# Self-attention: a head's row minima transposed by one eight-column product, laid out as two rows by a transfer

**Profile.** One profiled execution on the slowest core, in us unless ns is written; L12 is line 12 of the kernel. 1 busy time (PEld: TensorE's weight loads), 2 busy tenths in 40 slices (PEclk: granted clock), 3 DMA queues, 4 the chain that ended last, 5 costly groups with the idle time before them and its releaser, 6 DMA issues. The chain is left out here.

```text
span 1484.9 us, 25133 instructions
## 1 busy us (share of the span) xinstructions
PE 1324.0 (89%) x7857; PEld 1179.5 (79%) x7857; DVE 889.7 (60%) x2585; ACT 720.9 (49%) x1335; POOL 268.8 (18%) x318
## 2 busy tenths in 40 slices
PE   5799999999599999989998828777899999999997
PEld 3688888888487987877976827666699999999997
DVE  5813434343447758848747776488466676666664
ACT  2211111111146546446536513421488888888885
POOL 0044242411321000300000042144100101111011
PEclk9999999999779999999999958978999999999999
DMA  6000000000200000000000030000423233233310
GB/s 182 0 29 29 1 28 7 21 0 0 91 1 0 1 0 1 1 0 0 0 0 0 1 108 1 0 1 0 96 65 74 66 78 71 68 70 77 72 47 15
DMA packets 39361, 48.55 MB, mean 33 GB/s; under 512 B 5494, under 2 KB 23420, under 8 KB 39036
## 3 DMA queue, kind: packets, MB, share of 16 engines
q1 hardware_dynamic: 39292, 47.69, 12.7%
HBM read 18.31 MB, written 4.19 MB: 15 GB/s over the span
## 5 line engine op out<-in xcount | busy, mean ns | idle before, releaser
L1861 PEld LDWEIGHTS t_banks<-t_v,t_prob 128*128 128x128 f32 x2048 | 268.2, 192 | 21.4
L1861 PE MATMUL t_banks<-t_v,t_prob 128*128 128x66 f32 x2048 | 256.3, 268 | 0.0
L1747 DVE CUSTOM_DVE_ANT_0 t_masked<-t_banks,t_mask 128x512 f32<-128x512 f32 x256 | 176.3, 690 | 90.2 <-PE t_banks L1831 89.2
L891 ACT ACTIVATE d_gates<-d_banks,d_gate_bias 128x256 f32<-128x256 f32 (+2 forms) x312 | 157.9, 565 | 23.0 <-PE d_banks L98 20.7
L1676 ACT ACTIVATE t_prob<-t_banks 128x512 f32<-128x512 f32 x256 | 152.7, 596 | 18.0 <-PE t_banks L1848 14.3
L1681 ACT COPY t_banks<-t_mask_t 128x512 f32<-128x512 f32 x256 | 151.1, 590 | 9.2 <-PE t_banks L1904 1.1
L96 PE MATMUL d_banks<-d_h_split,d_wih_split 128*128 128x256 f32 (+2 forms) x312 | 107.3, 344 | 33.4 <-DVE d_h_split L946 27.0
L1848 PE MATMUL t_banks<-t_stack 98*128 98x512 f32 x256 | 117.2, 458 | 0.0
L98 PE MATMUL d_banks<-d_h_split,d_wih_split 128*128 128x256 f32 (+2 forms) x312 | 104.9, 336 | 0.0
L97 PE MATMUL d_banks<-d_h_split,d_wih_split 128*128 128x256 f32 (+2 forms) x312 | 104.8, 336 | 0.0
L1831 PE MATMUL t_banks<-t_stack 96*128 96x512 f32 x256 | 101.6, 399 | 0.0
(11 more groups left out here) (353 smaller groups left out, 3324.0 us busy)
## 6 DMA issues: line engine op xcount, KB each, us to landing
t_stack<-t_qk SPq DMA_DIRECT2D x192, 128.0 KB, 2.4
x_all<-in_x SPq DMA_DIRECT2D x16, 256.0 KB, 5.5
xt<-in_xT SPq DMA_DIRECT2D x16, 256.0 KB, 2.6
out<-x_all SPq DMA_DIRECT2D x16, 256.0 KB, 2.3
s_adjt<-in_adjT SPq DMA_DIRECT2D x1, 1024.0 KB, 5.2
s_adj<-in_adj SPq DMA_DIRECT2D x1, 1024.0 KB, 7.9
d_at<-in_adjT SPq DMA_DIRECT2D x1, 1024.0 KB, 5.4
d_wih<-in_WihT SPq DMA_DIRECT2D x1, 1024.0 KB, 4.9
```

What stands on the lines that cost most here:

```text
L891: act.activation(gates[:, k % 2, GATE[gate], 0:columns(k)], ps[:, n % RING, 0:columns(k)], ACT.Tanh, bias=gate_b[:, p - 1, GATE[gate]:GATE ...
L1747: dve.tensor_tensor_reduce(masked[:, t % 2], ps[:, S + t % 2], mask[:, c], 1.0, -BIG, ALU.add, ALU.min, low[:, m % 4, c:c + 1]).then_inc(m ...
L1861: last = pe.matmul(ps[:, O + m % 2, 2 * q * (DH + 1):2 * (q + 1) * (DH + 1)], prob[:, m % 4, c, q * P:(q + 1) * P], v_w[:, j, c, two:two + ...
```

**Timings so far.**

| what | value |
|---|---|
| the profiled execution | 1486.77 us, span 1484.9 us |
| TensorE busy, whole span | 1324.0 us (89%) |
| TensorE busy from 1200 to 1350 us | 150.00 of 150.00 us, granted clock 1.00 |
| VectorE, ScalarE busy in the same stretch | 101.32 us, 132.94 us |
| line 1838, the four turning products | x256, mean 229 ns |
| line 1708, ScalarE's copy of the two rows | x64, mean 573 ns |
| lines 1753 and 1755, the split, VectorE | x64 each, mean 166 and 164 ns |
| line 1621, the transfers of the stack, issue to landing | median 2.4 us |

**Reference program.**

```python
qkv = (h @ W).reshape(Bn, Nn, 3, H, HEAD_DIM).transpose(2, 0, 3, 1, 4)
q, k, v = (qkv[0], qkv[1], qkv[2])
mask = jnp.where(adj == 0, -jnp.inf, 0.0)
scores = jnp.einsum('bhid,bhjd->bhij', q, k) / np.sqrt(HEAD_DIM) + mask
attn = jax.nn.softmax(scores, axis=-1)
out = jnp.einsum('bhij,bhjd->bhid', attn, v)
```

**Patch.** The eight columns (high parts of the four chunks, then the low parts) become the weights of one product, which gives eight rows of 128. ScalarE copies them to a buffer, and two transfers lay them out as two rows of 512 on partitions 96 and 97; TensorE waits for these transfers in front of a head's turned scores. The product moves from the end of slot 1 of each four to the start of slot 0, ScalarE's copy from slot 2 to slot 0, VectorE's split from slot 0, behind its masking, to slot 3 of the four before, ahead of its masking. The plain scores run nine slots ahead in place of eight.

```diff
--- before.py
+++ after.py
@@ -1561,7 +1561,8 @@
         v_w = sb("t_v", [P, BODY, C, HEADS, DH + 1])
         masked = sb("t_masked", [P, 2, N])
         low = sb("t_low", [P, 4, C])
-        low_s = sb("t_low_split", [P, 2, C, 2], F32R)
+        low_s = sb("t_low_split", [P, 2, 2, C], F32R)
+        low_rows = sb("t_low_rows", [2 * C, 4, P], F32R)
         prob = sb("t_prob", [P, 4, C, N])
         recip = sb("t_recip", [P, 2, C])
         o_all = sb("t_o_all", [P, BODY, C, D])
@@ -1573,13 +1574,14 @@
         qk_ready, qk_hi, qk_lo = (count(n, 2 * BODY) for n in ("qk_ready", "qk_hi", "qk_lo"))
         v_ready, v_done = (count(n, BODY) for n in ("v_ready", "v_done"))
         stacked = [count(f"stacked{m}", 16 * 3) for m in range(BHD)]
+        row_in = [count(f"row_in{m}", 16 * 2) for m in range(BHD)]
         s_ready, masked_done, seeded, t_ready, exp_done = (count(n, BT) for n in (
             "s_ready", "masked_done", "seeded", "t_ready", "exp_done"))
         low_hi, low_lo, row_ready, row_done, o_ready, rec_done, o_done = (count(n, BHD) for n in (
             "low_hi", "low_lo", "row_ready", "row_done", "o_ready", "rec_done", "o_done"))
         filled, identity, primed, stored = sem("t_filled"), sem("t_identity"), sem("t_primed"), sem("t_stored")
         BODIES = BATCH // BODY
-        AHEAD = 2 * C
+        AHEAD = 2 * C + 1
         TAIL = 14
 
         def run(eng, prologue, slot):
@@ -1603,6 +1605,10 @@
 
             wait(eng, stacked[m % BHD], g, 48 * (m // BHD) + 47)
 
+        def wait_row(eng, g, m):
+
+            wait(eng, row_in[m % BHD], g, 32 * (m // BHD) + 31)
+
         def slots_of_batch(t, table):
 
             return [(what, t // TILES + ahead) for at, ahead, what in table if t % TILES == at]
@@ -1621,12 +1627,23 @@
                     sp.dma_start(f(stack[r * DH:(r + 1) * DH, n % BODY, h]), f(qk[rows, n % BODY, pick])
                                  ).then_inc(stacked[m % BHD].sem, 16)
 
+            def row_to_stack(g, m):
+
+                wait_apart(sp, row_done, g, m)
+                wait_apart(sp, t_ready, g, C * (m - BHD + 1) - 1)
+                for i in range(2):
+                    sp.dma_start(f(stack[96 + i:97 + i, m // HEADS % BODY, m % HEADS, 0]).rearrange("a (c q) -> a c q", c=C),
+                                 f(low_rows[i * C:(i + 1) * C, m % 4])).then_inc(row_in[m % BHD].sem, 16)
+
             def start():
-                credit(sp, *stacked)
+                credit(sp, *stacked, *row_in)
                 for m in range(BHD):
                     restack(0, m)
+                row_to_stack(0, 0)
 
             def slot(g, t, inside):
+                if t % C == 0 and inside(t // C + 1, C):
+                    row_to_stack(g, t // C + 1)
                 if t % C == C - 1 and inside(t // C + BHD, C):
                     restack(g, t // C + BHD)
                 if t % TILES == 13 and inside((t - 29) // TILES, TILES):
@@ -1704,8 +1721,8 @@
             def row(g, m):
 
                 wait(act, row_ready, g, m)
-                wait(act, t_ready, g, C * (m - BHD + 1) - 1)
-                act.copy(stack[96:98, m // HEADS % BODY, m % HEADS, 0], ps[0:2, R]).then_inc(row_done.sem, 1)
+                wait_row(act, g, m - 4)
+                act.copy(low_rows[:, m % 4], ps[0:2 * C, R, m % 4 * P:(m % 4 + 1) * P]).then_inc(row_done.sem, 1)
 
             def start():
                 credit(act, exp_done, seeded, xt_hi, qk_hi, v_done, row_done)
@@ -1730,7 +1747,7 @@
                     exponent(g, t)
                 if inside(t + 2):
                     seed(g, t + 2)
-                if t % C == 2 and inside(t // C + 1, C):
+                if t % C == 0 and inside(t // C + 1, C):
                     row(g, t // C + 1)
                 for what, n in slots_of_batch(t, ((8, 1, v_copy), (10, 3, turned_x), (12, 3, q_high), (14, 3, k_high))):
                     if inside(n, TILES):
@@ -1750,9 +1767,9 @@
             def split_low(g, m):
                 wait(dve, masked_done, g, C * m + C - 1)
                 wait(dve, row_ready, g, m - 2)
-                dve.tensor_copy(low_s[:, m % 2, :, 0], low[:, m % 4]).then_inc(low_hi.sem, 1)
+                dve.tensor_copy(low_s[:, m % 2, 0], low[:, m % 4]).then_inc(low_hi.sem, 1)
                 wait(dve, low_hi, g, m)
-                dve.tensor_tensor(low_s[:, m % 2, :, 1], low[:, m % 4], f(low_s[:, m % 2, :, 0]), ALU.subtract
+                dve.tensor_tensor(low_s[:, m % 2, 1], low[:, m % 4], f(low_s[:, m % 2, 0]), ALU.subtract
                                   ).then_inc(low_lo.sem, 1)
 
             def turned_x(g, n):
@@ -1790,12 +1807,14 @@
                 mask_scores(0, 6)
                 k_low(0, 2)
                 mask_scores(0, 7)
+                split_low(0, 1)
+                mask_scores(0, 8)
 
             def slot(g, t, inside):
+                if t % C == C - 1 and inside(t // C + 2, C):
+                    split_low(g, t // C + 2)
                 if inside(t + AHEAD):
                     mask_scores(g, t + AHEAD)
-                if t % C == 0 and inside(t // C + 1, C):
-                    split_low(g, t // C + 1)
                 if t % C == 1 and inside((t - 9) // C, C):
                     m = (t - 9) // C
                     j, h = m // HEADS % BODY, m % HEADS
@@ -1833,16 +1852,15 @@
 
             def low_row(g, m):
                 wait(pe, low_lo, g, m)
-                wait(pe, row_done, g, m - 1)
-                for c in range(C):
-                    last = pe.matmul(ps[0:2, R, c * P:(c + 1) * P], low_s[:, m % 2, c], ident_r[:], start=True, stop=True)
-                last.then_inc(row_ready.sem, 1)
+                wait(pe, row_done, g, m - 4)
+                pe.matmul(ps[0:2 * C, R, m % 4 * P:(m % 4 + 1) * P], low_s[:, m % 2].rearrange("p i c -> p (i c)"), ident_r[:],
+                          start=True, stop=True).then_inc(row_ready.sem, 1)
 
             def turned_scores(g, t):
 
                 m, c = t // C, t % C
                 if c == 0:
-                    wait(pe, row_done, g, m)
+                    wait_row(pe, g, m)
                 wait(pe, seeded, g, t)
                 j, h = m // HEADS % BODY, m % HEADS
                 pe.matmul(ps[:, T + t % 2], stack[:, j, h, 1, c * P:(c + 1) * P], stack[:, j, h, 0],
@@ -1934,8 +1952,11 @@
                 keep_clock(3)
                 pe.wait_ge(filled, 2)
                 scores(0, 7)
+                scores(0, 8)
 
             def slot(g, t, inside):
+                if t % C == 0 and inside(t // C + 1, C):
+                    low_row(g, t // C + 1)
                 if inside(t):
                     turned_scores(g, t)
                 if isinstance(g, int) and g == 0 and t < C + 2:
@@ -1944,8 +1965,6 @@
                     scores(g, t + AHEAD)
                 if inside((t - 5) // C, C):
                     output(g, (t - 5) // C, (t - 5) % C)
-                if t % C == 1 and inside(t // C + 1, C):
-                    low_row(g, t // C + 1)
                 for what, n in slots_of_batch(t, ((8, 1, v), (10, 3, turn_x), (12, 3, q), (14, 3, k))):
                     if inside(n, TILES):
                         if what is v:
```

**After the run.** The kernel now needs 0.58% more time.

The changed kernel takes 1498.13 us (median of 11 runs, 1494.53 to 1502.59) against 1491.07 us for the kernel before (11 runs). The ratio is 1.0058, 95% interval 1.004 to 1.0077: slower by 0.4 to 0.8%, about 6 to 11 us. The profiled execution has a span of 1493.0 us against 1484.9 us, at the same mean granted clock of 0.948.

The account below looks back on a forecast made before the run. The prediction took TensorE to bound the stage; 11 us saved by the single product, 17 us of added waits and 1 us at the start summed to +7 us, about 1499 us, range 1481 to 1507.

Parts of the forecast that it names:

- Where the time is bound: Attention stage, 1200 to 1350 us: TensorE busy in all 150 us at full clock, so its work or waits add directly.
- The gain of the single product: Turning products on TensorE: three of four fall away, 0.17 us a head over 64 heads, 11 us less.
- The waits: Slots 12 and 16 of thirteen batches: TensorE waits some 0.65 us each for VectorE's split, 17 us more.
- The transfers in the running batches: Row's transfers, issued some 2 us into the slot, should land about 1 us before the next head needs them.
- The start: Start of the stage: the first row queues behind eight stack transfers, perhaps 1 us more.
- The sum: Whole kernel: -11 + 17 + 1 = +7 us, about 1499 us; slower by over 0.5% given 0.38.
- The other side: Rival: split in time as VectorE and ScalarE run further ahead; 11 us less, 1481 us; faster by over 0.5%: 0.27.

**Why the prediction was right, and where it was not.**

The main cause of the longer time: in 13 of the 16 batches TensorE waits twice for VectorE's split of the row minima, and that costs 1.35 us a batch, some 17 us, more than the 11 us that the single product gives. With the product moved from the start to the end of its slot and nothing else changed, a batch went from 26.50 to 25.15 us and the kernel from 1498.13 to 1478.54 us.

- Where the time is bound. The prediction took TensorE as the bound, busy for all of 150 us at full clock, so that each saved or waited microsecond counts. That held: of the 8.1 us between the two spans, 7.5 us lie in this stage.
- The gain of the single product, forecast as three times 0.057 us, 0.17 us a head, 11 us in all. With the waits removed a batch took 0.70 us less than in the kernel before, 0.175 us a head, 11.2 us over 64 heads: the step held. The whole kernel gained less, since its start stayed 1.9 us longer and its first batch gained nothing (26.56 against 25.91 us): the profiled spans, at one clock, are 1476.5 and 1484.9 us, 8.4 us apart. That the medians are 11.9 us apart (1478.54 against 1490.45 us, ratio 0.9938, interval 0.9915 to 0.9961) and so look like the forecast is luck. The Trainium skill, "TensorE: Matmul & The Clock Gate", section "Back-to-back issue gap", gives about 56 ns as the isolated gap between products of 128 columns at full clock, and about 81 ns for a sustained stream of weight loads and such products. The trace agrees with the first: four products, each behind a weight load of two columns, took 57 ns each from load to load.
- The waits. The forecast followed the chain of one batch, from the transposes of x over ScalarE's copy and VectorE's low part to the split, and the same for K four slots later: 0.65 us each time, 1.3 us a batch, 17 us in all. Measured were slots longer by 0.70 and 0.75 us than in the kernel before, of which the product itself is some 0.09 us, and 1.35 us a batch. Two separate moves, of TensorE's product to the end of its slot and of VectorE's split ahead of the low part, each removed them (1478.54 and 1483.22 us), so it is the order of split and low part that costs. With the old four products and no transfers, but at the new places, the kernel took 1507.29 us: the loss belongs to the moves, not to the product.
- The transfers in the running batches. Forecast: about 1 us of slack. TensorE waited for them in none of the heads but the very first; in one head looked at, the last bytes moved by 1263.75 us, 1.3 us before the weight load that needed them.
- The start. The forecast gave it perhaps 1 us, for the first row's transfers queued behind eight stack transfers. They did queue: ScalarE had the row ready at 1061.85 us, and its transfers were issued at 1066.10 us, behind the last of the stack transfers. But the step was mis-sized, and a second cause was missing: the start is 1.9 us longer, and two delays that end nearly together share it. TensorE now needs the split of the second head before its first turned scores and waits 1.25 us for it, and right behind that 0.2 us more for the first row's transfers. Either alone leaves the start as long: with the moves but no transfers the start was 1.9 us longer than before, and with the product at the end of its slot, so that the split came in time, TensorE waited 1.6 us for the transfers and the start was again some 1.9 us longer.
- The sum. Forecast +7 us; measured 7.1 us by the medians and 8.1 us by the spans at one clock. Of the 8.1 us, 5.6 us lie from the first to the last turned scores, where the forecast had 6 us, 1.9 us in the start, where it had 1 us, and 0.5 us ahead of the stage, where the program is the same. The last three batches prepare no x, Q and K, so they only gain (0.68 us, 0.68 us and 1.16 us); the sum had allowed for it.
- The other side. The prediction's rival was that the split gets through in time because VectorE and ScalarE run further ahead than the rows of before show. They did not: in the two slots of each of the 13 batches the split came too late.
- The product at the old places, an expectation from after the result, was wrong in size: for the new product and its transfers with every step back in its old slot I expected 70 to 90 us more, and one execution took 315 us more (1805.45 us). The waits were priced, the clock was not: the granted clock fell from 1.00 to 0.50 after the first waits for transfers of 1.8 to 2.9 us a head, and was at 0.5 to 0.6 to the end; where it had risen again, it fell with the next waits. With seven idle products in each of those waits the clock stayed at 1.00 and the time was 1594.15 us (one execution, on another chip). The Trainium skill, "TensorE: Matmul & The Clock Gate", section "HAM oscillation — how this bites in real kernels", describes a kernel that is re-throttled by waiting 3 to 5 us for transfers between its bursts of products; the two runs agree in kind, with 0.50 and 1.00 granted, but the waits here were shorter than that kernel's. The waits of the changed kernel itself, recorded with 0.36 and 0.44 us, left the clock at 1.00.

**What to carry to other kernels.**

When a small step moves earlier on the engine that sets the time, look at what stands right ahead of it on the engine that feeds it, in the worst slot and not on average: VectorE was busy for 60% of the span, and a 0.36 us split behind one 0.69 us instruction still cost TensorE 17 us. A consumer placed at the end of its slot, or a producer placed ahead of an instruction that itself waits for another engine, kept the gain here. Where two new delays end together, taking away one of them gives nothing back, as at the start of this stage. Price a new recurring wait on TensorE twice, once as time and once for what it may do to the granted clock.

**What the runs showed that I had not expected.**

The clock: with the new product and its transfers at the old places, waits of 1.8 to 2.9 us a head, in a TensorE that was otherwise nearly full, were followed by a granted clock of 0.5 to 0.6 for 700 us, and adding 441 products made that kernel 211 us faster.

VectorE's cast of 128 x 4 minima, 0.17 us elsewhere, took 0.76 us in one slot of this batch of the changed kernel, and its mean over all 64 went from 166 to 280 ns. In the timeline it ends with GpSimd's addition:

```profile
1263.38 1.28 POOL L1679 TENSOR_TENSOR ln_sum<-x_all,t_o_all 128x512 f32<-128x512 f32 x1 [19.71 <-DVE t_o_all L1829]
...
1263.93 0.76 DVE L1770 CAST t_low_split<-t_low 128x4 fp32r<-128x4 f32 x1
```

1263.93 + 0.76 = 1264.69, and the addition ends at 1264.66. The move of the split put it beside that addition, once a batch; no wait of TensorE came of it. No run took the addition away, but the other traces bear it out: in the changed kernel, in the two where the product or the split stands at another place of the schedule, and in the one with the moves alone, exactly the 15 casts that overlap an addition take 0.60 to 0.77 us, and each ends 0.02 to 0.04 us behind it, whether it began some 0.55 or some 0.70 us into it. In the kernel before no cast overlaps an addition, and all 64 take 0.16 to 0.18 us. The Trainium skill, "GPSIMD Engine Reference", section "Specifications", has GpSimd share its memory interfaces with VectorE and contend with some of VectorE's instructions; these rows fit that.
